# Scales of the down weights: rows copied to all partitions by DMA and applied by GpSimd, instead of rows spread by TensorE and applied by VectorE

## The chip, the cores and the metric

The kernel runs on one core of a Trainium2 chip. The metric is the device time of one execution in microseconds (us). A core has TensorE (PE, with its weight loads PEld), VectorE (DVE), ScalarE (ACT), GpSimd (POOL) and SyncE (SP, which here issues DMAs).

## The reference

Four rounds of cross attention and feed-forward on x (2048 rows of 512). The change lies in the last feed-forward, a gated one with int4-like weights in groups of 128 rows; I = 1792:

```python
def dequantize(imatrix, scales, zeros, group_size, out_dtype):
    rs = jnp.repeat(scales, group_size, axis=0)
    rz = jnp.repeat(zeros, group_size, axis=0)
    return ((imatrix.astype(rs.dtype) - rz.astype(rs.dtype)) * rs).astype(out_dtype)
...
gate = jax.nn.silu(jnp.dot(x, gate_proj))
up = jnp.dot(x, up_proj)
return jnp.dot(gate * up, down_proj)
...
x = x + jnp.tanh(g_ffn[3]) * _L3_ffn_ref(_layernorm(x, axis=-1), ...)
```

`down_w` is 1792x512. Its 14 groups of 128 rows are 14 chunks, and each chunk has one row of 512 zeros and one row of 512 scales, the same for all its 128 rows.

## The kernel before

`gated_phase` is the last stage of the kernel. Its work is cut into 4 passes (n, 512 rows of x each) of 14 steps (c, 128 columns of the hidden width each), 56 steps s in all. A step makes the gate and up partial products (`partial`, four k for GATE and four for UP, two matmuls each into one of four PSUM banks of `ring`), evacuates the even k on ScalarE and the odd k on VectorE, adds the two halves on GpSimd (`add_parts`), takes silu on ScalarE, multiplies on VectorE (`product`, tile `hf`), splits the result into two bf16 parts (`h_high_part` on ScalarE, `h_low` on GpSimd), and two steps later multiplies with the down weights (`down`, 12 matmuls into `out`).

Pass 0 also makes the weights. While step c runs, chunk c+1 is prepared: for gate, up and down TensorE spreads the chunk's row of zeros over 128 partitions with one matmul against a column of `pick` (`zero`), and VectorE subtracts it from the integers (`centre`). For the down weights alone a second matmul spreads the row of scales (`scale`), VectorE multiplies with it (`scaled`, tile `w_f`), and ScalarE and GpSimd split the product in two bf16 parts (`down_high`, `down_low`). The rows of scales are made ready once at the start of the stage: they are split in three bf16 parts so that the matmul gives them in full precision, by two casts and two SCALAR_TENSOR_TENSORs on VectorE that depend on each other. SyncE loads the integers of chunk c, 768 KB, into one of two slots once chunk c-2 is centred.

All spread rows and partial products take turns in the four banks, in the order of a list. An item waits until the item four places before it is evacuated, and every engine works strictly in its own order:

```python
order += [("part", s, GATE, k) for k in range(KC)] + [("zero", c + 1, 0)] * more
order += [("part", s, UP, k) for k in range(2)] + [("zero", c + 1, 1)] * more
order += [("part", s, UP, k) for k in range(2, KC)] + [("zero", c + 1, 2), ("scale", c + 1)] * more
```

`more` holds in steps 0 to 12 of pass 0. From step 3 to 11 of a pass the next pass's rows are normalized too: `moments` and GpSimd's `norm` in steps 3, 5, 7, 9, `normalized` (tile `f_tiles`) in steps 4, 6, 8, 10, transposes (`turn`, `turned_low`) in steps 5, 7, 9, 11.

Of the kernel before, what the change touches and what calls it, by code (L numbers as in the profile page):

```python
# [3048 lines left out]
def gated_buffers(env):  # L3049

    words = env.staged.tile
    slots = words[:, W3_AT:W3_AT + 2 * 3 * D].bitcast(I32).rearrange("p (k u c) -> p k u c", k=2, u=3)
    zeros = words[0:3 * C3, ROWS3_AT:ROWS3_AT + D].bitcast(I32)
    scales = words[0:3 * C3, ROWS3_AT + D:ROWS3_AT + 2 * D]
    return slots, zeros, scales


def gated_prefetch(nc, env, d, sp):

    slots, zeros, scales = gated_buffers(env)  # L3060
    sp.dma_start(zeros, d["f3_zeros"]).then_inc(env.f3_in, 16)
    sp.dma_start(scales, d["f3_scales"]).then_inc(env.f3_in, 16)
    for k in range(2):
        sp.dma_start(slots[:, k].rearrange("p u c -> p (u c)"), d["f3_w"][:, k, :]).then_inc(env.f3_w_in[k], 16)


def gated_phase(nc, env, d, out):

    with ExitStack() as ctx:
# [3 lines left out]
        w_int, zeros, scales = gated_buffers(env)  # L3073
# [3 lines left out]
        pick = sb("pick", [K3, K3 + C3], BF16)  # L3077
        pick_f = sb("pick_f", [K3, K3 + C3 + 2])
        zero_rows = sb("zero_rows", [K3, D], BF16)
        scale_parts = [sb(f"scale_parts{i}", [K3, D], BF16) for i in range(3)]  # L3080
        s_cols = sb("s_cols", [P, C3, 2, KC])
        centred = sb("centred", [P, D])
# [15 lines left out]
        const_in, const_set, rows_ready, pick_ready, scale_link = map(sem, (  # L3098
            "const_in", "const", "rows_ready", "pick_ready", "scale_link"))
# [46 lines left out]
        def _(pool):  # L3146
# [17 lines left out]

            def down_low(c):
# [4 lines left out]
            for t in range(ST):  # L3170
                norm(t)
            for s in range(STEPS):
# [8 lines left out]
                add_parts(s, UP)  # L3181
            h_low(STEPS - 1)

        @block.tensor
        def _(pe):
# [9 lines left out]
            def zero(c, u):  # L3195
# [4 lines left out]
                                 start=True, stop=True).then_inc(ring_full, 1)  # L3200

            def scale(c):
                key = ("scale", c)
                if c == 0:
                    pe.wait_ge(scale_link, 5)
                wait_bank(pe, key)
                nc.tensor.matmul(bank(key)[:], pick[:, K3 + c:K3 + c + 1].broadcast_to([K3, P]), scale_parts[2][:],  # L3207
# [35 lines left out]
            scale(0)  # L3243
            for s in range(STEPS + LAG):
# [25 lines left out]
                if more:  # L3270
                    zero(c + 1, 2)
                    scale(c + 1)
# [6 lines left out]
        def _(act):  # L3279
# [26 lines left out]
            def down_high(c):  # L3306
                act.wait_ge(dve_out, count["scale", c])
# [25 lines left out]
        def _(dve):  # L3333
# [28 lines left out]
            def centre(c, u):  # L3362
# [4 lines left out]
                target = wgu[:, c, u, :] if u < 2 else centred[:]  # L3367
                nc.vector.tensor_tensor(target, w_int[:, c % 2, u, :], bank(key)[:], ALU.subtract).then_inc(dve_out, 1)  # L3368

            def scaled(c):  # L3370
                key = ("scale", c)
                dve.wait_ge(ring_full, at[key] + 1)
                dve.wait_ge(dve_out, count["zero", c, 2])
                if c >= 2:
                    dve.wait_ge(w_ready, c - 1)
                nc.vector.tensor_tensor(w_f[:, c % 2, :], centred[:], bank(key)[:], ALU.mult).then_inc(dve_out, 1)
# [24 lines left out]
            for t in range(ST):  # L3401
# [3 lines left out]
                if t == 0:  # L3405
                    dve.wait_ge(env.f3_in, 32)
                    nc.vector.tensor_copy(zero_rows[:], zeros).then_inc(rows_ready, 1)
                if t == 1:
                    dve.wait_ge(const_in, 32)
                    nc.vector.tensor_copy(pick[:], pick_f[:, 0:K3 + C3]).then_inc(pick_ready, 1)  # L3410
# [4 lines left out]
            for p in range(2):  # L3415
                nc.vector.tensor_copy(scale_parts[p][:], scales).then_inc(scale_link, 1)
                dve.wait_ge(scale_link, 2 * p + 1)
                target = scales if p == 0 else scale_parts[2][:]
                nc.vector.scalar_tensor_tensor(target, scale_parts[p][:], pick_f[:, K3 + C3 + p:K3 + C3 + p + 1], scales,
                                               ALU.mult, ALU.add).then_inc(scale_link, 2 if p else 1)  # L3420
                dve.wait_ge(scale_link, 2 * p + 2)
            centre(0, 2)
            scaled(0)
            for s in range(STEPS):
# [21 lines left out]
                if more:  # L3446
                    centre(c + 1, 2)
                    scaled(c + 1)
# [48 lines left out]
def layouts(inputs, np):  # L3497
# [41 lines left out]
                                  for n in ("w1", "w3")], 1)  # L3539
# [14 lines left out]
    out["f3_scales"] = np.concatenate([i["L3_ffn_down_s"]] * 3)  # L3554
    out["f3_cols"] = np.stack([i[f"L3_ffn_{n}_s"].reshape(KC, C3, P).transpose(2, 1, 0) for n in ("gate", "up")], 2)
    col = lambda cond: np.where(cond, 1.0, 0.0).astype(np.float32)
    row = np.arange(3 * C3)
    out["f3_pick"] = np.concatenate([np.eye(3 * C3, dtype=np.float32), col(row[:, None] % C3 == np.arange(C3)),
                                     -col(row[:, None] >= C3), -col(row[:, None] >= 2 * C3)], 1)
# [17 lines left out]
```

## Time and profile before

| | |
|---|---|
| median of 3 runs | 2565.33 us (2562.86 to 2568.36) |
| profiled execution, its own time | 2563.48 us |
| its span, first to last instruction | 2561.7 us |
| mean granted TensorE clock | 0.954 |
| PE busy | 2297.3 us (90%) |
| DVE busy | 1867.6 us (73%) |
| ACT busy | 1299.2 us (51%) |
| POOL busy | 1115.1 us (44%) |

The profiled execution lies 1.85 us under the median. Positions in the trace are microseconds from the start of the span. The gated stage runs from about 2163 to 2562. Busy shares are means over stages with different limits, so what a change in one stage is worth is read in that stage.

### The profile page before, as it was taken

How to read it: one execution, taken by the hardware profiler on the slowest of the kernel's cores; microseconds unless marked ns; L12 is line 12 of the kernel's file. 1: busy time of each engine (PE TensorE's matmuls, PEld its weight loads, DVE VectorE, ACT ScalarE, POOL GpSimd, SP SyncE). 2: the span in 40 equal slices, each digit the busy share in tenths (PEclk: the TensorE clock that was granted, in tenths of full speed). 3: DMA queues.
4: the chain of work that ended last, by engine and by line, in shares of the span. 5: the costliest groups of instructions: out<-in, count | busy, mean ns of one | idle time of the engine just before them, and what ended most of it. 6: DMA issues, size and time to landing. Idle time of an engine off the chain costs nothing. (4 is left out here: it accounts for less than half of the span.)

```text
span 2561.7 us, 42487 instructions
## 1 busy us (share of the span) xinstructions
PE 2297.3 (90%) x16315; PEld 1262.2 (49%) x16496; DVE 1867.6 (73%) x3042; ACT 1299.2 (51%) x2523; POOL 1115.1 (44%) x914
## 2 busy tenths in 40 slices
PE   5899999999999999778868987668999996999999
PEld 3455555555555555445544544324444443334444
DVE  6667676767676766557757997948888884887765
ACT  5544444444444444335533444546777773556665
POOL 5323232423232321213334443655665653566665
PEclk8999999999999999889978999879999997999999
DMA  5010101010101000010010001010000000310000
GB/s 198 17 42 1 42 2 42 1 42 2 42 1 42 1 34 1 27 59 18 18 59 10 5 5 32 1 40 26 18 26 18 21 10 2 99 58 9 17 17 17
DMA packets 27545, 71.92 MB, mean 28 GB/s; under 512 B 3218, under 2 KB 12050, under 8 KB 25548
## 3 DMA queue, kind: packets, MB, share of 16 engines
q1 hardware_dynamic: 27340, 69.14, 7.8%
q8 instruction: 134, 2.20, 0.4%
q14 instruction: 71, 0.58, 0.1%
HBM read 63.89 MB, written 4.19 MB: 27 GB/s over the span
## 5 line engine op out<-in xcount | busy, mean ns | idle before, releaser
L456 PE MATMUL a_ring<-a_w,a_ot 128*128 128x512 bf16 x1504 | 336.1, 380 | 2.0 <-issue 0.3
L380 PE MATMUL a_ring<-x_high,a_w 128*128 128x512 bf16 x961 | 297.1, 380 | 1.5
L3383 DVE SCALAR_TENSOR_TENSOR f_part<-f_ring,f_s_cols,f_part 128x512 f32<-128x512 f32 x224 | 167.8, 749 | 91.6 <-ACT f_part L3293 87.5
L300 POOL TENSOR_TENSOR a_q_r<-a_q_se,a_minus_half 128x16 f32<-128x16 f32 x32 | 92.8, 2900 | 324.6 <-DVE a_q_se L721 324.6
L3220 PE MATMUL f_ring<-f_xt,f_wgu 128*128 128x512 bf16 x877 | 231.1, 383 | 3.1 <-ACT f_part L3293 0.7
L456 PEld LDWEIGHTS a_ring<-a_w,a_ot 128*128 128x128 bf16 x1536 | 145.8, 98 | 174.1 <-issue 8.3
L3293 ACT ACTIVATE f_part<-f_ring,f_s_cols 128x512 f32<-128x512 f32 x224 | 153.2, 685 | 120.4 <-PE f_ring L3220 120.4
L3157 POOL TENSOR_TENSOR f_part<-f_part 128x512 f32<-128x512 f32 x112 | 159.3, 1423 | 120.4 <-DVE f_part L3383 120.4
L380 PE MATMUL a_ring<-x_low,a_w 128*128 128x512 bf16 x512 | 194.6, 380 | 1.9 <-issue 0.2
L543 ACT ACTIVATE a_sc<-a_sc 128x1024 f32<-128x1024 f32 x32 | 33.8, 1057 | 317.3 <-DVE a_sc L666 317.3
L3233 PE MATMUL f_out<-f_wd,f_h 128*128 128x512 bf16 x657 | 178.7, 380 | 4.4 <-POOL f_h L3162 3.2
L364 PE MATMUL a_ring<-a_w,ctx_high 128*128 128x256 bf16 x1024 | 172.7, 276 | 6.3 <-DVE x_res L727 5.4
L291 POOL TENSOR_TENSOR a_sc<-a_sc,a_rden 128x1024 f32<-128x1024 f32 x32 | 60.8, 1901 | 261.9 <-DVE a_rden L673 261.9
L2664 POOL TENSOR_TENSOR a_qe<-a_qe,a_rqsum 128x1024 f32<-128x1024 f32 x64 | 121.7, 1902 | 121.5 <-DVE a_rqsum L2972 121.5
L380 PEld LDWEIGHTS a_ring<-x_high,a_w 128*128 128x128 bf16 x1024 | 100.4, 98 | 120.2 <-issue 7.4
L684 DVE TENSOR_TENSOR a_q<-a_ring,a_q 128x512 bf16<-128x512 f32 x128 | 88.2, 689 | 86.5 <-ACT a_q L537 85.8
L364 PE MATMUL a_ring<-a_w,ctx_low 128*128 128x256 bf16 x512 | 140.9, 275 | 0.0
L3220 PEld LDWEIGHTS f_ring<-f_xt,f_wgu 128*128 128x128 bf16 x896 | 85.9, 98 | 109.2 <-issue 6.4
L536 ACT ACTIVATE a_q_sq<-a_ring 128x512 f32<-128x512 f32 x128 | 76.5, 598 | 122.1 <-PE a_ring L380 122.1
L2951 DVE TENSOR_REDUCE a_nmax<-a_k 128x2 f32<-128x1024 f32 x64 | 78.3, 1223 | 62.4 <-PE a_k L2711 62.3
L364 PEld LDWEIGHTS a_ring<-a_w,ctx_high 128*128 128x128 bf16 x1024 | 98.6, 99 | 32.8 <-DVE x_res L727 14.7
L688 DVE TENSOR_TENSOR a_q_sq<-a_q_sq 128x512 bf16<-128x512 f32 x128 | 113.3, 885 | 0.0
(390 smaller groups left out, 5485.2 us busy)
## 6 DMA issues: line engine op xcount, KB each, us to landing
staged<-in_w SPq DMA_DIRECT2D x7, 2560.0 KB, 9.1
staged<-in_f_w SPq DMA_DIRECT2D x14, 768.0 KB, 4.2
x_res<-in_x SPq DMA_DIRECT2D x4, 1024.0 KB, 13.5
e_c_f<-in_ctx SPq DMA_DIRECT2D x8, 512.0 KB, 3.8
last_rows_f<-in_ctx SPq DMA_DIRECT2D x16, 256.0 KB, 3.1
last_ct<-in_ctxT SPq DMA_DIRECT2D x16, 256.0 KB, 2.8
out_x<-x_res SPq DMA_DIRECT2D x16, 256.0 KB, 2.0
a_w<-in_ctxT SPq DMA_DIRECT2D x3, 1024.0 KB, 13.0
```

The source lines that it names most:

```text
L300: nc.gpsimd.tensor_tensor(q_r[:], q_se[:], minus_half[:], ALU.pow).then_inc(rq_ready, 1)
L364: last = nc.tensor.matmul(out[:, j * KVCOLS:(j + 1) * KVCOLS], env.ct[a][:, c, t * P:(t + 1) * P], wg[b][:, WKV0 + c * KVCOLS:WKV0 + (c + ...
L380: last = nc.tensor.matmul(out[:], wg[a][:, cols:cols + HD0], env.xt[b][:, c, (k % NS) * W:(k % NS + 1) * W], start=(c == 0 and i == 0), st ...
L456: last = nc.tensor.matmul(out[:], ot[a][:, h, t * P:(t + 1) * P], wg[b][:, WO0 + h * D:WO0 + (h + 1) * D], start=(h == 0 and i == 0), stop ...
L684: nc.vector.tensor_tensor(q[1][:, :, h, :], bank(n, k, QI + h)[:].rearrange("p (b s) -> p b s", s=S), q[0][:, :, h, :], ALU.subtract)\
L688: nc.vector.tensor_tensor(q_sq16[1][:, :, h, :], q_sq[:, h % 2], q_sq16[0][:, :, h, :], ALU.subtract).then_inc(sq_ready, 1)
L2664: nc.gpsimd.tensor_tensor(e, e, rqsum[:, n].unsqueeze(3).broadcast_to([P, 2, H3, HD3]), ALU.mult)\
L3157: nc.gpsimd.tensor_tensor(part[:, s % 2, i, 0, :], part[:, s % 2, i, 0, :], part[:, s % 2, i, 1, :], ALU.add).then_inc(summed, 1)
L3220: last = nc.tensor.matmul(bank(key)[:], wgu[:, c, i, k * P:(k + 1) * P], xt[p][:, n % 2, k, :], start=(p == 0), stop=(p == 1))
L3233: last = nc.tensor.matmul(out_ps[t][:], h[a][:, s % 3, t * P:(t + 1) * P], wd[b][:, c, :], start=(c == 0 and p == 0), stop=(c == C3 - 1 an ...
L3293: nc.scalar.activation(part[:, s % 2, i, k // 2, :], bank(key)[:], ACT.Copy, scale=s_cols[:, c, i, k:k + 1]).then_inc(act_out, 1)
L3383: nc.vector.scalar_tensor_tensor(acc, bank(key)[:], s_cols[:, s % C3, i, k:k + 1], acc, ALU.mult, ALU.add).then_inc(dve_out, 1)
```

## The change

The matmul that spreads a row of scales, and VectorE's multiplication with it, are gone, as is the splitting of the scales into three parts at the start. Instead SyncE loads each chunk's row of scales from DRAM to all 128 partitions (256 KB written, in f32) into one of two slots of `scale_rows`, and GpSimd multiplies (`down_scale`), after its second addition of the step before. `centred` gets two slots. The load of the integers now stands behind the load of the row in SyncE's queue, and both wait for `down_scale` of two chunks before. The zeros are spread as they were.

```diff
-        order = [("turn", t) for t in range(ST)] + [("zero", 0, u) for u in range(3)] + [("scale", 0)]
+        order = [("turn", t) for t in range(ST)] + [("zero", 0, u) for u in range(3)]
...
-            order += [("part", s, UP, k) for k in range(2, KC)] + [("zero", c + 1, 2), ("scale", c + 1)] * more
+            order += [("part", s, UP, k) for k in range(2, KC)] + [("zero", c + 1, 2)] * more
...
+            def load_rows(c):
+                sp.dma_start(scale_rows[:, c % 2], d["f3_scales"][c:c + 1, :].broadcast_to([P, D]))\
+                    .then_inc(rows_in[c % 2], 16)
+
+            load_rows(0)
+            load_rows(1)
             for c in range(2, C3):
+                sp.wait_ge(down_scaled, c - 1)
+                load_rows(c)
                 sp.wait_ge(dve_out, count["zero", c - 2, 2])
...
+            def down_scale(c):
+                pool.wait_ge(rows_in[c % 2], 16 * (c // 2 + 1))
+                pool.wait_ge(dve_out, count["zero", c, 2])
+                if c >= 2:
+                    pool.wait_ge(w_high, c - 1)
+                nc.gpsimd.tensor_tensor(w_f[:, c % 2, :], centred[:, c % 2, :], scale_rows[:, c % 2, :], ALU.mult)\
+                    .then_inc(down_scaled, 1)
...
                 add_parts(s, UP)
+                if n == 0 and c + 1 < C3:
+                    down_scale(c + 1)
...
             def down_high(c):
-                act.wait_ge(dve_out, count["scale", c])
+                act.wait_ge(down_scaled, c + 1)
...
-            for p in range(2):
-                nc.vector.tensor_copy(scale_parts[p][:], scales).then_inc(scale_link, 1)
-                dve.wait_ge(scale_link, 2 * p + 1)
-                target = scales if p == 0 else scale_parts[2][:]
-                nc.vector.scalar_tensor_tensor(target, scale_parts[p][:], pick_f[:, K3 + C3 + p:K3 + C3 + p + 1], scales,
-                                               ALU.mult, ALU.add).then_inc(scale_link, 2 if p else 1)
-                dve.wait_ge(scale_link, 2 * p + 2)
             centre(0, 2)
-            scaled(0)
...
                 if more:
                     centre(c + 1, 2)
-                    scaled(c + 1)
```

On VectorE, at the start of the stage, these are the instructions from the first centred weights to the end of step 0 before the change (`f_wgu` and `f_centred` are the outputs of `centre`, `f_w_f` of `scaled`, `f_part` of `partial`):

```order
L3368 TENSOR_TENSOR f_wgu<-staged,f_ring 128x512 x2
L3416 CAST f_scale_parts<-staged 42x512
L3419 SCALAR_TENSOR_TENSOR staged<-f_scale_parts,f_pick_f,staged 42x512
L3416 CAST f_scale_parts<-staged 42x512
L3419 SCALAR_TENSOR_TENSOR f_scale_parts<-f_scale_parts,f_pick_f,staged 42x512
L3368 TENSOR_TENSOR f_centred<-staged,f_ring 128x512
L3376 TENSOR_TENSOR f_w_f<-f_centred,f_ring 128x512
L3383 SCALAR_TENSOR_TENSOR f_part<-f_ring,f_s_cols,f_part 128x512 x2
L3368 TENSOR_TENSOR f_wgu<-staged,f_ring 128x512
L3383 SCALAR_TENSOR_TENSOR f_part<-f_ring,f_s_cols,f_part 128x512
```

The same place after the change:

```order
L3379 TENSOR_TENSOR f_wgu<-staged,f_ring 128x512 x2
L3379 TENSOR_TENSOR f_centred<-staged,f_ring 128x512
L3386 SCALAR_TENSOR_TENSOR f_part<-f_ring,f_s_cols,f_part 128x512 x2
L3379 TENSOR_TENSOR f_wgu<-staged,f_ring 128x512
L3386 SCALAR_TENSOR_TENSOR f_part<-f_ring,f_s_cols,f_part 128x512
L3379 TENSOR_TENSOR f_wgu<-staged,f_ring 128x512
L3386 SCALAR_TENSOR_TENSOR f_part<-f_ring,f_s_cols,f_part 128x512
L3379 TENSOR_TENSOR f_centred<-staged,f_ring 128x512
```

Four instructions at the start and one in each chunk are gone, and nothing has come in their place.

On GpSimd, steps 1 to 3 of pass 0 before (`f_part` is `add_parts`, `f_h` is `h_low`, `f_wd` is `down_low`, `f_rstd` is `norm`):

```order
L3157 TENSOR_TENSOR f_part<-f_part 128x512 x2
L3162 TENSOR_TENSOR f_h<-f_hf,f_h 128x512
L3167 TENSOR_TENSOR f_wd<-f_w_f,f_wd 128x512
L3157 TENSOR_TENSOR f_part<-f_part 128x512 x2
L3162 TENSOR_TENSOR f_h<-f_hf,f_h 128x512
L3167 TENSOR_TENSOR f_wd<-f_w_f,f_wd 128x512
L3152 TENSOR_TENSOR f_rstd<-f_var_eps,f_minus_half 128x1
```

And the same stretch after:

```order
L3178 TENSOR_TENSOR f_w_f<-f_centred,f_scale_rows 128x512
L3165 TENSOR_TENSOR f_part<-f_part 128x512
L3170 TENSOR_TENSOR f_h<-f_hf,f_h 128x512
L3183 TENSOR_TENSOR f_wd<-f_w_f,f_wd 128x512
L3165 TENSOR_TENSOR f_part<-f_part 128x512
L3178 TENSOR_TENSOR f_w_f<-f_centred,f_scale_rows 128x512
L3165 TENSOR_TENSOR f_part<-f_part 128x512
L3170 TENSOR_TENSOR f_h<-f_hf,f_h 128x512
L3183 TENSOR_TENSOR f_wd<-f_w_f,f_wd 128x512
L3160 TENSOR_TENSOR f_rstd<-f_var_eps,f_minus_half 128x1
```

The multiplication stands between the last addition of one step and the first of the next.

## Rows read from the trace of the kernel before

**Rows 1.** Busy: start:end, us, PE, PEld, DVE, ACT, POOL (x), PEclk, DMA, GB/s

```profile
2178.00:2285.00 107.00, 101.06 (x401) 36.73 (x408) 94.49 (x140) 58.36 (x94) 61.41 (x54) 0.96 0.28 89
2286.00:2373.00 87.00, 86.11 (x402) 40.16 (x408) 61.32 (x99) 56.49 (x90) 60.01 (x48) 1.00 0.04 13
```

**Rows 2.** VectorE in order of time, start of the stage: start, duration, instruction

```profile
2172.99 1.27 DVE L3368 TENSOR_TENSOR f_wgu<-staged,f_ring 128x512 bf16<-128x512 int32 x2
...
2176.70 0.69 DVE L3368 TENSOR_TENSOR f_centred<-staged,f_ring 128x512 f32<-128x512 int32 x1
```

**Rows 3.** TensorE in order of time, same place; idle time before it in brackets

```profile
2176.73 0.60 PE L3207 MATMUL f_ring<-f_scale_parts,f_pick 42*128 42x512 bf16 x1 [3.62 <-DVE f_scale_parts L3419]
2177.66 3.19 PE L3220 MATMUL f_ring<-f_xt,f_wgu 128*128 128x512 bf16 x7 [0.34 <-DVE f_centred L3368]
```

**Rows 4.** Busy time by stretch, where the granted clock rises

```profile
2180.00:2182.00 2.00, 2.00 (x6) 0.39 (x4) 1.10 (x2) 1.21 (x2) 0.27 (x1) 0.50 0.46 190
2182.00:2184.00 2.00, 2.00 (x8) 0.55 (x6) 1.05 (x3) 0.96 (x2) 2.00 (x2) 0.93 0.00 0
```

**Rows 5.** VectorE in order of time, step 2 of pass 0

```profile
2197.57 0.75 DVE L3383 SCALAR_TENSOR_TENSOR f_part<-f_ring,f_s_cols,f_part 128x512 f32<-128x512 f32 x1 [1.53 <-ACT f_part L3293]
...
2198.85 1.36 DVE L3391 TENSOR_TENSOR f_hf<-f_sg,f_part 128x512 f32<-128x512 f32 x1
...
2202.22 0.68 DVE L3368 TENSOR_TENSOR f_centred<-staged,f_ring 128x512 f32<-128x512 int32 x1
2202.99 0.69 DVE L3376 TENSOR_TENSOR f_w_f<-f_centred,f_ring 128x512 f32<-128x512 f32 x1
2203.93 0.75 DVE L3383 SCALAR_TENSOR_TENSOR f_part<-f_ring,f_s_cols,f_part 128x512 f32<-128x512 f32 x1 [0.25 <-ACT f_part L3293]
```

**Rows 6.** TensorE in order of time, end of step 2 of pass 0

```profile
2200.98 0.39 PE L3199 MATMUL f_ring<-f_zero_rows,f_pick 42*128 42x512 bf16 x1
2201.53 0.39 PE L3207 MATMUL f_ring<-f_scale_parts,f_pick 42*128 42x512 bf16 x1 [0.16 <-DVE f_wgu L3368]
2201.85 0.82 PE L3233 MATMUL f_out<-f_wd,f_h 128*128 128x512 bf16 x3
```

**Rows 7.** GpSimd in order of time, steps 2 and 3 of pass 0

```profile
2198.40 1.27 POOL L3157 TENSOR_TENSOR f_part<-f_part 128x512 f32<-128x512 f32 x1 [2.65 <-DVE f_part L3383]
2200.95 1.15 POOL L3162 TENSOR_TENSOR f_h<-f_hf,f_h 128x512 bf16<-128x512 f32 x1 [1.29 <-ACT f_h L3304]
...
2203.18 1.27 POOL L3157 TENSOR_TENSOR f_part<-f_part 128x512 f32<-128x512 f32 x1
2206.27 1.26 POOL L3157 TENSOR_TENSOR f_part<-f_part 128x512 f32<-128x512 f32 x1 [1.81 <-DVE f_part L3383]
...
2211.05 0.55 POOL L3152 TENSOR_TENSOR f_rstd<-f_var_eps,f_minus_half 128x1 f32<-128x1 f32 x1
```

**Rows 8.** VectorE in order of time, steps 6 to 10 of pass 0

```profile
2236.25 1.15 DVE L3351 TENSOR_SCALAR f_tiles<-x_res,f_mv,f_rstd 128x512 f32<-128x512 f32 x1
...
2246.85 0.75 DVE L3383 SCALAR_TENSOR_TENSOR f_part<-f_ring,f_s_cols,f_part 128x512 f32<-128x512 f32 x1 [0.53 <-ACT f_part L3293]
...
2263.47 0.75 DVE L3383 SCALAR_TENSOR_TENSOR f_part<-f_ring,f_s_cols,f_part 128x512 f32<-128x512 f32 x1 [0.53 <-ACT f_part L3293]
```

**Rows 9.** The line of `product`: ns min/median/max, first and last start

```profile
L3391 DVE TENSOR_TENSOR f_hf<-f_sg,f_part x56: 679/682/1378, 2190.1 to 2551.9; 128x512 f32<-128x512 f32 x56
```

**Rows 10.** VectorE in order of time, an attention stage

```profile
626.57 1.18 DVE L688 TENSOR_TENSOR a_q_sq<-a_q_sq 128x512 bf16<-128x512 f32 x1
```

**Rows 11.** GpSimd in order of time, the same place

```profile
626.05 1.16 POOL L283 TENSOR_TENSOR a_w<-staged,a_w 128x512 bf16<-128x512 f32 x1
627.15 1.07 POOL L281 CAST a_w<-staged 128x512 bf16<-128x512 f32 x1
```

**Rows 12.** DMA issues: count, KB each, median us to landing

```profile
staged<-in_f_w SPq DMA_DIRECT2D x14, 768.0 KB, 4.2
...
last_rows_f<-in_ctx SPq DMA_DIRECT2D x16, 256.0 KB, 3.1
```

More of the change, by code:

```diff
@@ L3053, in gated_buffers @@
     zeros = words[0:3 * C3, ROWS3_AT:ROWS3_AT + D].bitcast(I32)
-    scales = words[0:3 * C3, ROWS3_AT + D:ROWS3_AT + 2 * D]
-    return slots, zeros, scales
+    return slots, zeros
 def gated_prefetch(nc, env, d, sp):
-    slots, zeros, scales = gated_buffers(env)
+    slots, zeros = gated_buffers(env)
     sp.dma_start(zeros, d["f3_zeros"]).then_inc(env.f3_in, 16)
-    sp.dma_start(scales, d["f3_scales"]).then_inc(env.f3_in, 16)
     for k in range(2):
@@ L3072, in gated_phase @@
         ps = lambda n, shape: ctx.enter_context(nc.psum_tensor(f"f3_{n}", shape, F32))
-        w_int, zeros, scales = gated_buffers(env)
+        w_int, zeros = gated_buffers(env)
         K3 = 3 * C3
@@ L3076, in gated_phase @@
         wd = [sb(f"wd{part}", [P, C3, D], BF16) for part in range(2)]
-        pick = sb("pick", [K3, K3 + C3], BF16)
-        pick_f = sb("pick_f", [K3, K3 + C3 + 2])
+        pick = sb("pick", [K3, K3], BF16)
+        pick_f = sb("pick_f", [K3, K3])
         zero_rows = sb("zero_rows", [K3, D], BF16)
-        scale_parts = [sb(f"scale_parts{i}", [K3, D], BF16) for i in range(3)]
+        scale_rows = sb("scale_rows", [P, 2, D])
         s_cols = sb("s_cols", [P, C3, 2, KC])
-        centred = sb("centred", [P, D])
+        centred = sb("centred", [P, 2, D])
         w_f = sb("w_f", [P, 2, D])
@@ L3097, in gated_phase @@
         out_ps = [ps(f"out{t}", [P, D]) for t in range(ST)]
-        const_in, const_set, rows_ready, pick_ready, scale_link = map(sem, (
-            "const_in", "const", "rows_ready", "pick_ready", "scale_link"))
+        const_in, const_set, rows_ready, pick_ready, down_scaled = map(sem, (
+            "const_in", "const", "rows_ready", "pick_ready", "down_scaled"))
+        rows_in = [sem(f"rows_in{k}") for k in range(2)]
         ring_full, act_out, dve_out, turned_high = map(sem, ("ring_full", "act_out", "dve_out", "turned_high"))
@@ L3171, in _ @@
                 norm(t)
+            down_scale(0)
             for s in range(STEPS):
@@ L3199, in zero @@
                 nc.tensor.matmul(bank(key)[:], pick[:, i:i + 1].broadcast_to([K3, P]), zero_rows[:],
[L3200 to L3207, printed above, removed]
                                  start=True, stop=True).then_inc(ring_full, 1)
@@ L3242, in _ @@
                 zero(0, u)
-            scale(0)
             for s in range(STEPS + LAG):
@@ L3271, in _ @@
                     zero(c + 1, 2)
-                    scale(c + 1)
                 if back:
@@ L3366, in centre @@
                 dve.wait_ge(ring_full, at[key] + 1)
-                target = wgu[:, c, u, :] if u < 2 else centred[:]
+                if u == 2 and c >= 2:
+                    dve.wait_ge(down_scaled, c - 1)
+                target = wgu[:, c, u, :] if u < 2 else centred[:, c % 2, :]
                 nc.vector.tensor_tensor(target, w_int[:, c % 2, u, :], bank(key)[:], ALU.subtract).then_inc(dve_out, 1)
[L3370 to L3376, printed above, removed]
             def partial(s, i, k):
@@ L3405, in _ @@
                 if t == 0:
-                    dve.wait_ge(env.f3_in, 32)
+                    dve.wait_ge(env.f3_in, 16)
                     nc.vector.tensor_copy(zero_rows[:], zeros).then_inc(rows_ready, 1)
@@ L3409, in _ @@
                     dve.wait_ge(const_in, 32)
-                    nc.vector.tensor_copy(pick[:], pick_f[:, 0:K3 + C3]).then_inc(pick_ready, 1)
+                    nc.vector.tensor_copy(pick[:], pick_f[:]).then_inc(pick_ready, 1)
             for t in range(ST):
@@ L3553, in layouts @@
     out["f3_zeros"] = units("gate_z", "up_z", "down_z").reshape(3 * C3, D)
-    out["f3_scales"] = np.concatenate([i["L3_ffn_down_s"]] * 3)
+    out["f3_scales"] = i["L3_ffn_down_s"]
     out["f3_cols"] = np.stack([i[f"L3_ffn_{n}_s"].reshape(KC, C3, P).transpose(2, 1, 0) for n in ("gate", "up")], 2)
[L3556 to L3559, printed above, removed]
+    out["f3_pick"] = np.eye(3 * C3, dtype=np.float32)
     return {k: np.ascontiguousarray(v) for k, v in out.items()}
```

## The prediction, made before the changed kernel was run

> **What bounds the kernel now.** I read the busy times by stretch first, because the change touches pass 0 of the gated stage alone. Pass 0 takes 107 us and pass 1, with the same 14 steps but no weights to make, 87 us [rows 1]. In pass 1 TensorE is busy 86.11 of 87.00 us: nothing beyond it can be gained there. In pass 0 it is busy 101.06 of 107 and VectorE 94.49 of 107, so each is near its limit, and the 20 us between the passes are what making the weights costs. This also caps what the steps can give back. GpSimd is busy 61.41 us (57%) there.
>
> Then I read the engines in order of time at two places. At the start of the stage, TensorE idles 3.62 us before the spread of the scales, "until VectorE's f_scale_parts", and its first partial product starts at 2177.66 [rows 3]. VectorE meanwhile splits the scales: the first two centrings begin at 2172.99 and end at 2174.26, and the third begins only at 2176.70 [rows 2].
>
> In an ordinary step the period is 7.87 us (GpSimd's first additions start at 2198.40 and 2206.27 [rows 7]). TensorE waits 0.16 us for VectorE before the spread of the scales [rows 6]. VectorE idles 0.25 us and more before it gets ScalarE's half [rows 5]. So no engine sets the period alone: it is a loop. `product` on VectorE leads to U1's evacuation, this frees a bank, TensorE spreads the next rows, goes on to the next step's partials, ScalarE and VectorE evacuate them, and `product` follows.
>
> In this loop `product` takes 1.36 us [rows 5]. Its line's median is 0.682 us and its longest 1.378 [rows 9]. It starts at 2198.85, while GpSimd's addition runs from 2198.40 to 2199.67 [rows 7], and ends 0.54 us after it. GpSimd holds up VectorE's work that reads only SBUF; this is the resource into which the change puts more work.
>
> **The start of the stage.** The first partial needs only the first centring, which ends half-way through the pair that runs from 2172.99, at about 2173.65. The third centring follows at once. TensorE's first partial moves from 2177.66 to about 2173.75: **3.9 us** earlier [rows 2, 3]. What could cut this is the clock: the granted clock is 0.50 of full, that is 1.2 GHz, until about 2182, and 0.93 over the next 2 us [rows 4]. A partial matmul takes 3.19/7 = 0.46 us there [rows 3]. If the clock rises at the same moment as now, the 3.9 us gained are all spent at half speed, and about half of them, 2 us, remain. If it rises sooner than 3.9 us before that moment, since the hole of 3.62 us is gone, up to 1 us more is gained. I take 3.9: as much work at 1.2 GHz as now.
>
> SyncE issues the first two rows of scales behind two small loads at the start; 256 KB land in 3.1 us [rows 12], before 2170, and `down_scale(0)` starts about 2175 on an idle GpSimd. That is hidden.
>
> **The 13 steps that prepare a chunk.** On VectorE `scaled` goes. Centring starts at 2202.22 and `scaled` at 2202.99, a distance of 0.77 us that the wait for its own input is part of; with it gone VectorE has about 0.77 us less to do [rows 5]. On TensorE the item goes: from 2200.98 to 2201.85 there are 0.87 us for two items, and one item without a wait takes 2201.85 - 2201.53 = 0.32 [rows 6], so **0.55 us** less. The other 31 matmuls of the step stay.
>
> GpSimd gains one f32 multiplication of 128x512. The trace has no such one; its addition of the same shape and type takes 1.26 to 1.27 us, and I take 1.27 [rows 7]. The bounds are the 1.15 of the bf16 output below, and above 1.27 + 0.54 = 1.81, if a VectorE instruction like `product` gets in first each time. It now idles 1.29 us (waiting for the ScalarE half of h) and 1.81 us (waiting for VectorE) in a 7.87 us step, and the work comes exactly where the 1.81 stand. Its own loop becomes 7.87 - 1.81 + 1.27 = 7.33 us: **0.54** shorter. So an ordinary step gives 0.55 by TensorE and 0.54 by GpSimd; the two nearly meet, and the five ordinary steps (0, 1, 2, 11, 12) give 2.7.
>
> Steps 3 to 10 have the next rows' normalization. Two of them take 16.62 us (2246.85 to 2263.47 [rows 8]). VectorE saves 2x0.77 = 1.54. GpSimd's floor there is 2x7.33 + 0.55 for `norm` [rows 7], and about 0.45 because `normalized` gets in between (below): 15.66, a saving of 0.96. Between 0.48 and 0.77 a step I take 0.6. It can pass GpSimd's floor, because the 1.29 us idle closes when GpSimd is late: `product` then runs before the addition and h is ready behind it. Eight such steps give 4.8. All steps: 2.7 + 4.8 = 7.5, a mean of 0.58.
>
> **Contention.** What does a VectorE instruction do that meets two GpSimd instructions in a row? In the attention stage one starts at 626.57 [rows 10], GpSimd's runs until 627.21, and GpSimd's next, a cast, is up at 627.15 [rows 11]. VectorE's ends at 627.75, and the cast at 628.22, so VectorE went in between and waited for one only. `product` therefore waits for one instruction as now, and `normalized`, 1.15 us now behind the addition [rows 8], meets `down_low` or the addition, not both. I charge nothing. The Trainium skill (SBUF — State Buffer, section "SBUF: two separate sides") says that VectorE and GpSimd share a port pair as an exclusive lock, held for the whole instruction, the later one fully blocked. By that rule more GpSimd work can only block VectorE more, which speaks against the change; by it alone, one more blocked stretch of 1.27 us in each of the 13 steps would turn the sum into a loss. The rows on `product` agree with a lock; whether the queue behind it matters is the slower rival.
>
> **Waits added.** SyncE loads chunk c's integers only after `down_scale(c-2)`. In the step of rows 5 the centring ends at 2202.90, the addition at 2204.45, and the multiplication would end at 2205.7: 2.8 us later, and 0.4 for the row's issue. Landing takes 4.2 us, and with the 256 KB ahead 1.4 more at the same rate [rows 12]. So the integers land 8.8 us after the centring. They are needed two steps after the centring that follows the evacuation at 2197.57, which is 5.33 - 0.68 us before that point [rows 5]: 2 x 7.33 - 4.65 = 10.0 us after it. Some 1.2 us of cover remain. Behind a late load stand VectorE's centrings and all its evacuations, and TensorE waits for those. ScalarE's `down_high` waits for the multiplication ahead of U0's evacuation; it ends within 0.5 us of when ScalarE comes there, in time ScalarE idles.
>
> **Sum.** 3.9 + 7.5 = 11.4. Against the profiled execution, 2563.48 - 11.4 = 2552.1; it lies 1.85 under the median, so against the median **2553.9 us**.
>
> **Rivals.**
> - *GpSimd becomes the bound and its lateness spreads.* Against: the idle of 1.29 us that closes when GpSimd is late. For: additions already start late behind `down_low` [rows 7]. The steps would give 0.15 each, 2, and the start 3.9: 2559.4. Chance 0.13.
> - *Larger gain.* GpSimd is no limit, VectorE's 0.77 counts in every step (10.0), and the clock rises early (5): 2565.3 - 15 = 2550.3. Chance 0.15.
> - *The loads come late.* Should a row read 128 times from one place in DRAM be much slower than 3.1 us, the cover of 1.2 is gone. Twelve loads, each about 1 us too late, cancel the gain: 2565. Chance 0.06.
> - *Slower: `product` waits for `down_scale` and the addition behind it.* If GpSimd kept the ports across the two, 13 x 1.27 = 16.5 us would come in: 2565.3 - 11.4 + 16.5 = 2570. It decides from 0.88 us a step. Against it stands the cast of rows 11. Chance 0.07.
> - My forecast: 0.59.
>
> **Range and chances.** The forecast's own range is 2549 to 2559 (start 2 to 5, steps 0.3 to 0.77). With the two rivals beside it, 2547 to 2562, which leaves out the last two and a little. A change of 0.2%, 5.1 us, is what a measurement of this kernel can tell from none. Faster by more (below 2560.2): forecast and larger gain nearly whole, half of the first rival: 0.80. Same: 0.12. Slower: 0.08.
>
> **What would show it.** Right: the first partial matmul 3.9 us earlier, 7 to 8 us less for the 13 steps of pass 0; no wait of TensorE for scales; `down_scale` at 1.27 us, and GpSimd's 1.81 us of idle nearly gone; `product` still at most 1.38. Wrong: `product` or `normalized` above 2 us, VectorE's centring waiting for a DMA, step periods above 7.6, or a longer stretch at 1.2 GHz.

## The result, and the profile after

The changed kernel takes 2555.36 us (median of 6 runs, 2553.87 to 2556.22), the kernel before 2564.10 us (6 runs, 2562.77 to 2568.36). The ratio is 0.9963 [0.9953, 0.9973]: faster by 0.37%, and the medians lie 8.7 us apart. The prediction was 2553.9 in 2547 to 2562. The profiled execution took 2554.55 us with a span of 2552.8, 8.9 us under the span of before.

To find the 8.9 us I measure the gated stage in three pieces. G0 to G3 and U0 to U3 are the four gate and the four up partial products of a step. *Stage start* is VectorE's first BATCH_NORM_STATS2 of the stage, *first partial* TensorE's first recorded gate matmul. The *steps* are the distances between VectorE's evacuations of G3 (the second of the four each step has), from step 0 to step 13.

| | before | after | difference | predicted |
|---|---|---|---|---|
| stage start | 2163.32 | 2163.58 | +0.26 | 0 |
| stage start to first partial | 14.34 | 10.82 | -3.52 | -3.9 |
| steps 0 and 1 | 16.67 | 16.32 | -0.35 | -1.1 |
| step 2 | 7.87 | 7.31 | -0.56 | -0.55 |
| steps 3 to 10 | 65.90 | 61.85 | -4.05 | -4.8 |
| steps 11 and 12 | 16.18 | 15.47 | -0.71 | -1.1 |
| the 13 steps together | 106.62 | 100.95 | -5.67 | -7.5 |

Together this is 0.26 - 3.52 - 5.67 = -8.9 us, the whole difference of the spans. Pass 1 is unchanged. Busy time by stretch (start:end, us, PE, PEld, DVE, ACT, POOL, PEclk, DMA, GB/s), against [rows 1]:

```profile
2175.00:2276.00 101.00, 95.96 (x389) 35.82 (x394) 84.50 (x128) 58.50 (x94) 77.28 (x67) 0.96 0.45 125
2277.00:2364.00 87.00, 86.06 (x401) 40.15 (x409) 61.44 (x98) 56.29 (x90) 61.95 (x49) 1.00 0.04 13
```

Pass 0 is 6 us shorter. GpSimd is now busy 77% of it instead of 57%, VectorE 84% instead of 88%.

The start of the stage, VectorE and then TensorE in order of time, against [rows 2, 3]:

```profile
2173.24 1.28 DVE L3379 TENSOR_TENSOR f_wgu<-staged,f_ring 128x512 bf16<-128x512 int32 x2
2174.43 0.68 DVE L3379 TENSOR_TENSOR f_centred<-staged,f_ring 128x512 f32<-128x512 int32 x1
```

```profile
2171.90 1.46 PE L3218 MATMUL f_ring<-f_zero_rows,f_pick 42*128 42x512 bf16 x3
2174.40 3.19 PE L3231 MATMUL f_ring<-f_xt,f_wgu 128*128 128x512 bf16 x7 [1.04 <-DVE f_wgu L3379]
```

TensorE's idle of 3.62 us is 1.04 here. The group behind it shows 7 matmuls; in e2 and e3, below, it shows all 8, and the idle is 0.66. The third centring follows the second at once, as predicted.

Steps 3 and 4, VectorE's G3 and `product` and GpSimd, against [rows 5, 7]:

```profile
2201.26 0.75 DVE L3386 SCALAR_TENSOR_TENSOR f_part<-f_ring,f_s_cols,f_part 128x512 f32<-128x512 f32 x1 [0.76 <-ACT f_part L3302]
2202.55 1.36 DVE L3394 TENSOR_TENSOR f_hf<-f_sg,f_part 128x512 f32<-128x512 f32 x1
...
2208.59 0.75 DVE L3386 SCALAR_TENSOR_TENSOR f_part<-f_ring,f_s_cols,f_part 128x512 f32<-128x512 f32 x1 [0.47 <-ACT f_part L3302]
2209.26 0.69 DVE L3379 TENSOR_TENSOR f_wgu<-staged,f_ring 128x512 bf16<-128x512 int32 x1
2209.87 1.81 DVE L3394 TENSOR_TENSOR f_hf<-f_sg,f_part 128x512 f32<-128x512 f32 x1
```

```profile
2207.40 1.28 POOL L3165 TENSOR_TENSOR f_part<-f_part 128x512 f32<-128x512 f32 x1
2208.63 1.28 POOL L3178 TENSOR_TENSOR f_w_f<-f_centred,f_scale_rows 128x512 f32<-128x512 f32 x1
2209.86 1.27 POOL L3165 TENSOR_TENSOR f_part<-f_part 128x512 f32<-128x512 f32 x1
2212.42 1.16 POOL L3170 TENSOR_TENSOR f_h<-f_hf,f_h 128x512 bf16<-128x512 f32 x1 [1.29 <-ACT f_h L3313]
```

The distance from step 3 to step 4 is 2208.59 - 2201.26 = 7.33. GpSimd runs without a gap from 2207.40 to 2211.13 and then idles 1.29 us, exactly as before the change. The next two rows are groups by line (count, ns min/median/max, first and last start): the multiplication takes the 1.27 us that I took for it, and `product` reaches 1.81, once, in step 4 (its 11 others of steps 1 to 12 take 1.16 to 1.48). The third is the waits in pass 0 (engine and tile, waited for, us in total, times, longest): the 1.29 us comes 12 times.

```profile
L3178 POOL TENSOR_TENSOR f_w_f<-f_centred,f_scale_rows x14: 1262/1267/1285, 2175.3 to 2278.2; 128x512 f32<-128x512 f32 x14
...
L3394 DVE TENSOR_TENSOR f_hf<-f_sg,f_part x56: 679/682/1811, 2186.6 to 2543.0; 128x512 f32<-128x512 f32 x56
```

```profile
POOL f_h L3170 <- ACT f_h L3313: 15.5, 12, 1.3
...
ACT f_wd L3317 <- POOL f_w_f L3178: 9.3, 10, 1.5
```

DMA issues (KB each, median us to landing), against [rows 12]: the integers land in 6.3 us instead of 4.2, and no VectorE wait for a DMA appears in pass 0.

```profile
staged<-in_f_w SPq DMA_DIRECT2D x14, 768.0 KB, 6.3
...
f_scale_rows<-in_f_scales SPq DMA_DIRECT2D x14, 256.0 KB, 4.7
```

### The profile page after: what moved, and what is told of

Same layout as the page of the kernel before. It is cut to its first block and busy times, and to the rows that moved or that the text cites. A ratio compares the mean times of both kernels' runs of the same rounds, so it can differ in the third digit from the quotient of the medians.

```text
span 2552.8 us, 42478 instructions
## 1 busy us (share of the span) xinstructions
PE 2293.4 (90%) x16302; PEld 1262.1 (49%) x16482; DVE 1854.7 (73%) x3024; ACT 1299.1 (51%) x2523; POOL 1133.0 (44%) x928
```

## The experiments

Each was run in 5 rounds against the kernel before, whose median was 2564.24, 2563.92, 2563.39 and 2563.06 us in the four groups (e1 to e4, e5 to e8, e9 to e11, e12). *Pair* is steps 8 and 9 together. *Stage* is the span less the stage start, which itself lay between 2161.7 and 2165.6 although nothing ahead of it differs; so a comparison within 2 us goes by the stage and its pieces.

| | median us | ratio to before | stage | steps 0, 1 | step 2 | pair | 13 steps |
|---|---|---|---|---|---|---|---|
| before | 2564.10 | | 398.4 | 16.67 | 7.87 | 16.62 | 106.6 |
| after | 2555.36 | 0.9963 [0.9953, 0.9973] | 389.2 | 16.32 | 7.31 | 15.59 | 101.0 |
| e1 VectorE multiplies | 2562.72 | 0.9993 [0.9984, 1.0002] | 397.2 | 16.29 | 7.32 | 17.72 | 108.9 |
| e2 light multiplication | 2553.24 | 0.9961 [0.9947, 0.9974] | 388.3 | 16.29 | 7.32 | 15.48 | 100.1 |
| e3 table early | 2551.37 | 0.9949 [0.9936, 0.9963] | 386.5 | 13.29 | 7.54 | 15.60 | 98.2 |
| e4 product first | 2547.96 | 0.9933 [0.9920, 0.9947] | 382.6 | 14.00 | 7.32 | 15.08 | 96.3 |
| e5 multiply in the idle | 2560.41 | 0.9988 [0.9979, 0.9997] | 395.0 | 16.41 | 7.59 | 16.51 | 105.6 |
| e6 = e3 + e4 | 2546.60 | 0.9939 [0.9926, 0.9953] | 381.3 | 12.71 | 7.32 | 15.07 | 95.0 |
| e7 = e6 + e5 | 2555.51 | 0.9965 [0.9954, 0.9977] | 390.3 | 14.59 | 7.51 | 16.36 | 102.9 |
| e8 before, e3 + e4 | 2552.76 | 0.9960 [0.9947, 0.9974] | 388.3 | 13.26 | 7.54 | 15.67 | 98.5 |
| e9 late high | 2554.80 | 0.9968 [0.9956, 0.9980] | 389.2 | 16.31 | 7.32 | 15.59 | 100.9 |
| e10 = e6 + late high | 2545.96 | 0.9932 [0.9919, 0.9946] | 381.8 | 13.21 | 7.35 | 15.08 | 95.5 |
| e11 = e7 + late high | 2547.62 | 0.9942 [0.9928, 0.9955] | 382.7 | 13.26 | 7.32 | 15.08 | 95.5 |
| e12 = e5 + late high | 2555.01 | 0.9972 [0.9960, 0.9984] | 389.3 | 16.28 | 7.32 | 15.49 | 100.1 |

**e1: the rows by DMA, the multiplication on VectorE.**

```diff
-                nc.gpsimd.tensor_tensor(w_f[:, c % 2, :], centred[:, c % 2, :], scale_rows[:, c % 2, :], ALU.mult)\
+                nc.vector.tensor_tensor(w_f[:, c % 2, :], centred[:, c % 2, :], scale_rows[:, c % 2, :], ALU.mult)\
                     .then_inc(down_scaled, 1)
...
                 if more:
                     centre(c + 1, 2)
+                    down_scale(c + 1)
```

> Half of the change: the rows of scales come by DMA and no matmul spreads them, but the multiplication stays on VectorE, where it now reads two SBUF tiles. Theory A (TensorE's item and the start gave most; what VectorE was relieved of counts only in steps 3 to 10): the start keeps its 3.5 us, the ordinary steps about 0.5 each, steps 3 to 10 nothing, since VectorE has its 0.77 us back: about 6 us under the kernel before, 2558 to 2559. Rival (TensorE's 0.55 counts in all steps, VectorE had room): 9 us under it, as the whole change. Second rival (the multiplication now waits for GpSimd's ports): it takes up to 1.9 us instead of 0.69 each time, and the gain falls under 3 us.

The second rival came true: 1.5 us of gain, with an interval that takes in no change. The start was gained, step 2 fell to 7.32, but pairs grew by 1.1 us against before. VectorE's multiplication and GpSimd's addition at one place, in order of time:

```profile
2226.52 1.68 DVE L3375 TENSOR_TENSOR f_w_f<-f_centred,f_scale_rows 128x512 f32<-128x512 f32 x1
```

```profile
2226.38 1.27 POOL L3165 TENSOR_TENSOR f_part<-f_part 128x512 f32<-128x512 f32 x1
```

With both inputs in SBUF it meets the addition and ends 0.55 us behind it; `scaled`, with one input in PSUM, took 0.69 [rows 5]. Its line reads 693/1669/1772 ns (min/median/max), so more than half of the 14 pay. Of the 3.5 us gained at the start the steps give 2.3 back: without the move to GpSimd the rows by DMA are worth next to nothing.

**e2: GpSimd multiplies 8 columns of 512.** It leaves the other columns of the down weights out (a constant stands there).

```diff
-                nc.gpsimd.tensor_tensor(w_f[:, c % 2, :], centred[:, c % 2, :], scale_rows[:, c % 2, :], ALU.mult)\
+                nc.gpsimd.tensor_tensor(w_f[:, c % 2, 0:8], centred[:, c % 2, 0:8], scale_rows[:, c % 2, 0:8], ALU.mult)\
```

> The changed kernel with GpSimd's multiplication cut to 8 of 512 columns; the rest of w_f holds a constant, so the down weights are left out of the computation. Theory A (after the change GpSimd's own loop sets steps 3 to 10: additions, the 1.29 us wait, two subtractions, the multiplication): these steps get shorter by 0.2 to 0.4 us each and the time falls by 2 to 4 us. Rival (VectorE's and TensorE's loop through product sets them, and GpSimd only just keeps up): the two-step period stays at 15.5 and the time within 0.5 us of the changed kernel.

The multiplication takes 0.205 us (median), 1.06 less, and the 13 steps give 0.9 us in all, less than the 2 to 4 us of theory A. The medians lie 2.1 us apart, the stages 0.9. Of the 0.9 us step 4 gives 0.41 and each later pair 0.1. So GpSimd's multiplication costs little, and something else holds the pair at 15.48.

**e3: ScalarE's table early.**

```diff
+            act.wait_ge(const_set, 1)
+            nc.scalar.activation(early[:], minus_half[:], ACT.Silu)
             for t in range(ST):
                 turned(t)
```

> The changed kernel with one silu on a 128x1 tile as ScalarE's first work of the stage, so that the 1.28 us table load lies in its idle time. Theory (the first two steps gave almost nothing because the table load, which TensorE waits out, and the stretch at 1.2 GHz behind it set them): steps 0 and 1 lose 1.3 to 3 us and the clock does not fall again after 2188; time 1.5 to 3 us under the changed kernel. Rival (they are slow because the clock is still low and the pipeline fills): nothing changes, within 0.3 us.

In the changed kernel ScalarE loads the table for silu at the start of its step 1, within the distance from step 0 to step 1. TensorE idles 0.98 us behind it, then 0.93 us more for VectorE, and the granted clock falls to 0.50 (ScalarE and TensorE in order of time, then busy time by stretch):

```profile
2182.75 1.28 ACT L3307 ACT_TABLE_LOAD   x1
```

```profile
2185.31 0.60 PE L3231 MATMUL f_ring<-f_xt,f_wgu 128*128 128x512 bf16 x2 [0.98 <-ACT f_part L3302]
...
2188.72 0.39 PE L3218 MATMUL f_ring<-f_zero_rows,f_pick 42*128 42x512 bf16 x1 [0.93 <-DVE f_part L3386]
```

```profile
2188.00:2190.00 2.00, 0.98 (x3) 0.38 (x4) 1.92 (x3) 1.21 (x2) 1.26 (x2) 0.82 0.79 323
2190.00:2192.00 2.00, 2.00 (x6) 0.67 (x5) 1.38 (x3) 1.21 (x2) 2.00 (x2) 0.50 0.11 36
```

In e3 the load lies at 2162.39, ahead of the stage's work, and the same stretches run at full clock:

```profile
2188.00:2190.00 2.00, 2.00 (x11) 0.75 (x8) 1.11 (x3) 1.35 (x3) 2.00 (x3) 1.00 0.29 116
2190.00:2192.00 2.00, 2.00 (x10) 0.65 (x10) 2.00 (x3) 1.07 (x2) 2.00 (x2) 1.00 0.03 6
```

Steps 0 and 1 are 3.0 us shorter, as the theory had it: 1.42 in step 0, about the load itself, and 1.61 in step 1, where the clock no longer falls. Step 2 gives 0.2 back, so the stage is 2.8 us shorter (the medians 4.0). The kernel before has the same dip (0.51 at 2194 to 2196), so this cost is in both kernels and the change could not take it away. The load is not the only cause of the dip, as e4 shows.

**e4: product first.**

```diff
+                if s:
+                    product(s - 1)
                 if more:
                     centre(c + 1, 0)
                 if n and c == 1:
                     add_out(tile - 2 * ST)
-                if s:
-                    product(s - 1)
```

> The changed kernel with product ahead of the first centring on VectorE, as it stands in passes 1 to 3. Theory (product is held up by GpSimd's addition, which starts while VectorE centres): product takes 0.68 instead of 1.36 us, GpSimd's first addition 1.65 instead of 1.27 and its idle of 1.29 us goes; VectorE and GpSimd both have 0.6 us more, TensorE with 31 matmuls becomes the bound; 0.25 to 0.4 us a step, 3 to 5 us in all. Rival (the centring that now comes later frees its bank later, and TensorE waits for it): no gain or up to 2 us slower.

`product` now starts ahead of the addition and takes its 0.68; the addition takes 1.65 instead, and GpSimd's part of h follows at once. VectorE, then GpSimd, in order of time:

```profile
2208.50 0.68 DVE L3394 TENSOR_TENSOR f_hf<-f_sg,f_part 128x512 f32<-128x512 f32 x1
```

```profile
2208.66 1.65 POOL L3165 TENSOR_TENSOR f_part<-f_part 128x512 f32<-128x512 f32 x1 [0.46 <-DVE f_part L3386]
2210.28 1.15 POOL L3170 TENSOR_TENSOR f_h<-f_hf,f_h 128x512 bf16<-128x512 f32 x1
```

Pairs take 15.08, and TensorE is busy 97.59 of 100 us. The gain is larger than the 3 to 5 us expected: 7.4 us by the medians, 6.6 by the stage. Of the 6.6 us, steps 0 and 1 give 2.3, steps 2 to 12 give 2.4, and the three later passes 0.65 each. Those passes have no centring, but in their step 1 `product` stood behind `add_out`; that step falls from 6.69 to 6.04.

In steps 0 and 1 the table load is where it was, TensorE still idles 0.98 us behind it, and yet the clock stays up (ScalarE in order of time, then busy time by stretch; no stretch of 2 us from 2182 to 2200 is under 1.00). So the dip of the changed kernel needed both, the load and `product`'s late place:

```profile
2184.31 1.28 ACT L3307 ACT_TABLE_LOAD   x1
```

```profile
2190.00:2192.00 2.00, 2.00 (x10) 0.82 (x10) 1.77 (x4) 1.35 (x3) 2.00 (x3) 1.00 0.61 245
```

In the other steps the idle of 1.29 us was of the kernel's own making: `product` waited for the addition, ended 0.55 behind it, and ScalarE's h followed. An addition that starts later moves `product` by as much, and the idle never closes. The edit makes `product` both shorter and earlier (it no longer stands behind the centring); how much each gives was not told apart.

**e5: the multiplication in GpSimd's idle.**

```diff
                 add_parts(s, GATE)
+                if n == 0:
+                    down_scale(c)
...
-                if n == 0 and c + 1 < C3:
-                    down_scale(c + 1)
+                if n == 0:
+                    down_low(c)
```

The multiplication of chunk 0 ahead of the steps goes, and `down_low(c)` moves from behind `h_low` to behind the second addition. On ScalarE, `down_high(c)` moves from ahead of U0's evacuation to behind `h_high_part` and ahead of U2's, and SyncE loads the integers ahead of the row, without waiting for the multiplication.

> The changed kernel with GpSimd's multiplication moved: chunk c is multiplied in step c behind the step's first addition, where GpSimd idles 1.29 us before its part of h, instead of behind the second addition of step c-1. The splitting follows it (ScalarE's behind its half of h, GpSimd's behind the second addition), and the integers are loaded ahead of the row, no longer behind the multiplication. Theory: in the steps with normalization GpSimd's own loop is the bound (15.58 us for two steps), partly because that idle stays open. Filled, two such steps take about 15.1 to 15.3 us and the four pairs give 1 to 2 us; ordinary steps stay at 7.32, since TensorE bounds them. Total 1 to 2 us under the change. Rival: GpSimd's part of h comes later behind the multiplication and the down matmuls wait for it; pairs stay at 15.6 or grow, total same as the change or up to 3 us above it.

It cost 5 us against the change: my theory fell, and the loss is larger than the rival's 3 us. GpSimd's part of h did follow without a gap, yet steps grew, ordinary ones to 7.59 and pairs to 16.51. e12 below shows why.

**e6: table and product together.**

> The changed kernel with two edits that were each run alone: ScalarE's table for silu is loaded by a small activation at the start of the stage, and product stands ahead of the step's first evacuation on VectorE. Theory: both act on the pause of TensorE in the first steps, so they add up only in part. Table alone gave 4.0 us under the change, product alone 7.4, of which 2.3 us lie in the first two steps, where the table gives 3.0. I expect the first two steps to take about 13.3 us together (16.3 in the change), two steps with normalization 15.1, and a total 8 to 10 us under the change, 2545 to 2547. Rival: with product first TensorE never pauses long enough for the clock to fall, so the table's early load brings nothing more: total as product alone, 2548.

The total is as the theory had it, 8.8 us under the change. Steps 0 and 1 take 12.71, 1.3 less than with product alone. The rival was right on the clock, which already stays up in e4, but not on the gain: the 1.3 us lie in step 0 (7.72 to 6.30), about the length of the load.

**e7: all three.**

> The three edits together: early table, product first, and GpSimd's multiplication behind the first addition. Theory: with product first GpSimd's idle before h is closed already and TensorE sets the step at 7.32 us, so moving the multiplication gives nothing: within 1 us of the kernel with the other two edits. Rival: the multiplication now stands ahead of GpSimd's part of h with no idle left for it; h comes 1.3 us later and steps grow by 0.3 us or more, total 3 us or more above the kernel with the other two.

The rival in size (8.9 us above e6), not in cause. ScalarE and then VectorE in order of time show another queue:

```profile
2209.09 0.63 ACT L3317 ACTIVATE f_wd<-f_w_f 128x512 bf16<-128x512 f32 x1 [1.38 <-POOL f_w_f L3179]
2209.63 1.44 ACT L3302 ACTIVATE f_part<-f_ring,f_s_cols 128x512 f32<-128x512 f32 x2
...
2217.09 0.63 ACT L3317 ACTIVATE f_wd<-f_w_f 128x512 bf16<-128x512 f32 x1 [1.66 <-POOL f_w_f L3179]
```

```profile
2210.40 0.75 DVE L3388 SCALAR_TENSOR_TENSOR f_part<-f_ring,f_s_cols,f_part 128x512 f32<-128x512 f32 x1 [1.76 <-PE f_ring L3231]
```

ScalarE waits 1.38 us, elsewhere up to 1.66 us, for the multiplication, and U2's evacuation stands behind it: it starts at 2209.63 and takes 0.67. VectorE's evacuation of U3 adds to ScalarE's half and starts at 2210.40, when that is done. The profile puts its 1.76 us down to TensorE, but TensorE's matmuls for U3 had ended before 2209; the wait is for ScalarE. Both banks come free late.

**e9 to e12: `down_high` behind U2's evacuation** ("late high"), in the changed kernel, in e6, e7 and e5. The edit is shown as it stands in e7 and e5; in the other two `down_high` comes from ahead of U0's evacuation:

```diff
-                    if n == 0:
-                        down_high(c)
                     partial(s, UP, 2)
+                    if n == 0:
+                        down_high(c)
```

> The changed kernel with one edit on ScalarE: its part of the split of the down weights, which waits for GpSimd's multiplication (up to 1.5 us, 11 times), stands behind the evacuation of U2, the last of the step, instead of ahead of U0's. In the changed kernel two steps with normalization take 15.58 us and never less. Theory: the loop that sets them is addition, product (which the shared port holds back until the addition has ended), h, and GpSimd's part of h 1.29 us after the addition; ScalarE's wait lies beside it, so the pairs stay at 15.4 to 15.6 and the total within 1 us of the change. Rival: ScalarE's wait delays the bank of U0 and with it the step; then the four pairs fall towards 15.1 and the total by 1.5 to 2.5 us.

> The kernel with early table and product first, and ScalarE's part of the split behind the evacuation of U2. Theory: TensorE sets every step there (7.32 us, pairs of 15.08), so nothing is gained: within 1 us of the kernel without this edit (2546.6). Rival: GpSimd's part of the split comes later behind it, its additions slip, and the steps grow by 0.1 us or more, total 1.5 us or more above.

> The kernel with early table, product first and GpSimd's multiplication behind the first addition, which came out 8.9 us above the one without the last of these edits, now with ScalarE's part of the split behind the evacuation of U2. Theory: what cost the 8.9 us is ScalarE's wait of 1.4 to 1.7 us for the multiplication ahead of that evacuation; with it gone steps return from 7.5 and 8.05 to 7.32, pairs to 15.1, total 2546 to 2548. Rival: the cost is that GpSimd's part of h comes one multiplication (1.26 us) later and TensorE's down products wait for it; then the steps stay above 7.5 and the total at 2553 or more.

> The changed kernel with GpSimd's multiplication behind the first addition, as in the run that came out 5 us slower than the change (ordinary steps 7.59, two steps with normalization 16.52), and now ScalarE's part of the split behind the evacuation of U2. Product stays where it is. Theory: the 5 us came from ScalarE's wait for the multiplication (0.5 us a step) ahead of that evacuation, as with product first; without it ordinary steps return to 7.32 and two steps with normalization to 15.1 to 15.6, total at or up to 1.5 us under the change (2554 to 2556). Rival: here, with product behind the addition, GpSimd's part of h comes too late whatever ScalarE does; then ordinary steps stay at 7.5 or more and the total at 2558 or more.

All four theories held. From step 2 to step 12, e11 takes the same steps as e6, and e12 none longer than the changed kernel, so the growth in e7 and e5 came from ScalarE's queue. By the medians e11 regains 7.9 of e7's 8.9 us, and e12 the whole 5 us of e5. In e9 nothing moves: in the changed kernel ScalarE's waits (9.3 us in all) lie beside the loop. e12 has GpSimd's idle filled and takes the same steps as e2 with hardly any multiplication (100.1, pairs 15.49 and 15.48): with either, GpSimd is out of the loop, and `product` behind the addition holds the rest. Its total gains nothing, because the last chunk's multiplication now falls into step 13, which takes 6.96 instead of 6.04, in e11 too. In e12 `product` goes in between the addition and the multiplication, and the multiplication takes 1.73 (VectorE, then GpSimd, in order of time):

```profile
2208.92 1.36 DVE L3393 TENSOR_TENSOR f_hf<-f_sg,f_part 128x512 f32<-128x512 f32 x1
```

```profile
2208.47 1.27 POOL L3165 TENSOR_TENSOR f_part<-f_part 128x512 f32<-128x512 f32 x1
2209.68 1.73 POOL L3178 TENSOR_TENSOR f_w_f<-f_centred,f_scale_rows 128x512 f32<-128x512 f32 x1
```

**e8: the kernel before with e3's and e4's edits.**

> The kernel before, without the change, with the same two edits (early table, product first). It tells whether the change keeps its worth where TensorE alone sets the steps. Theory: the matmul that spreads the scales costs TensorE 0.55 us in each of 13 steps (7.1 us), and the start 3.5 us; so this kernel comes out about 10.7 us above the changed kernel with the two edits, 2555 to 2558, steps of 7.87 us. Rival: the change's gain came from loops through VectorE and GpSimd that the two edits shorten as well; then the two kernels lie 5 us or less apart.

It lies between the two expectations: 6.2 us above e6 by the medians, 7.0 by the stage, of which 3.5 are the start and 3.5 the steps. Pairs take 15.67 against 15.07, step 2 takes 7.54 against 7.32. TensorE in order of time, the place of [rows 6]:

```profile
2196.95 0.39 PE L3200 MATMUL f_ring<-f_zero_rows,f_pick 42*128 42x512 bf16 x1
2197.18 0.38 PE L3208 MATMUL f_ring<-f_scale_parts,f_pick 42*128 42x512 bf16 x1
2197.49 0.82 PE L3234 MATMUL f_out<-f_wd,f_h 128*128 128x512 bf16 x3
```

The two spreads take 2197.49 - 2196.95 = 0.54 instead of 0.87. With TensorE as the bound one more item costs 0.22 us in step 2, and 0.29 us a step over steps 3 to 10. The other 0.33 of "0.55 less" was waiting, which the change removes and `product` first removes as well.

## Why the prediction was right in its result, and where its steps missed

- **The total was closer than the gain.** The result is 1.5 us above the forecast, but the gain was 8.7 us by the medians where 11.4 were predicted. The sum went from 2565.33, the median of 3 runs before; with 6 runs that median is 2564.10, and these 1.2 us made up for part of the miss. That is luck.
- **The start, 3.9 predicted, 3.52 measured.** The mechanism was right. I took the first partial before at 2177.66; that group has 7 matmuls where e8 shows 8 (2176.65, x8, 13.96 us after its stage start), so one record was missing and the true start was about 2177.28. After the change the same holds (10.82 with x7, 10.44 where the first matmul is recorded, as in e1 to e4). At 2174.02 corrected, it lies where it was predicted to within 0.3 us; the distance before was shorter. The clock did as assumed: the stretch 2178 to 2180 has 0.74, before 2182 to 2184 had 0.93 [rows 4], so it rose about as much earlier as the work began.
- **Ordinary steps, 0.55 each.** Step 2 gave 0.56 and step 12 gave 0.59. The size was right; what it is made of was read as one item's work, and e8 shows 0.22 of work and 0.33 of waiting. The caution that GpSimd's own loop nearly meets it (7.33) was not what mattered: e2 has the same 7.32, and it is TensorE's own time there.
- **Steps 0 and 1, 1.1 predicted, 0.35 measured.** They are not ordinary steps. The table load, TensorE's idle behind it, `product`'s late place and the fall of the clock set them (e3, e4), and they are in both kernels. I had looked at step 2 and extended it.
- **Steps 3 to 10, 0.6 each predicted, 0.51 measured** (4.05 in all). This is the step that failed in its reasoning: "the 1.29 us idle closes when GpSimd is late: `product` then runs before the addition". It never did. `product` stayed behind the addition, up to 1.81 us, and the idle came 12 times at 1.29. The floor of 15.66 that I worked out for GpSimd held in size: in a pair GpSimd idles only twice 1.29 and 0.35 us, and its loop takes the 15.59. That it is the pair's time is a near thing, for another limit lies just below it: e2 and e12 take GpSimd out of the loop and give 0.1 us, e4 turns the order and gives 0.5.
- **Step 11, 0.55 predicted, 0.12 measured** (8.31 to 8.19; step 12 makes 0.59). With TensorE alone as the bound these two take 8.11 + 6.97 = 15.08, a pair like the others (e6), so the long step 11 is only a shift between the two. The sum of the two fell by 0.71, from 16.18 to 15.47; the other 0.39 is given by `product` first (e4, e6).
- **Contention.** `product` waited for one GpSimd instruction only: 1.81 is the whole addition and 0.54 behind it, though the multiplication ended as it began. GpSimd pays in turn: in e12 the multiplication takes 1.73 with `product` between it and the addition, as its rows show. The Trainium skill (SBUF — State Buffer, section "SBUF: two separate sides") counts a VectorE instruction with two SBUF inputs, beside a GpSimd instruction that reads SBUF, among those that the lock holds back; these rows agree, and so does e1, where the multiplication that had one input in PSUM [rows 5] came under the lock by having both in SBUF. The rival by which `product` would wait across two fell.
- **Waits added.** The integers landed in 6.3 us where I had 5.6, the rows in 4.7 us where I had 3.1, and the cover held. ScalarE's wait for the multiplication was up to 1.5 us, not within 0.5; e9 shows that it cost nothing.
- **Signs named in advance.** `down_scale` took its 1.27 us, TensorE waits for no scales, and of GpSimd's idle of 1.81 us 0.35 a pair is left. Two signs missed: the 13 steps gave 5.7 us and not 7 to 8, and `product` reached 1.81 us where at most 1.38 was forecast. The sign "step periods above 7.6" tells nothing: the forecast itself puts a step with normalization at 16.62 / 2 - 0.6 = 7.71.

The four misses (0.4 at the start, 0.75 in steps 0 and 1, 0.75 in steps 3 to 10, 0.4 in steps 11 and 12) make up the 2.2 us between the sum, 3.9 + 7.5, and the 9.2 us that came. Against the sum's own execution that was 2563.48 - 9.2 + 0.26 = 2554.5, as profiled.

## What to carry to other kernels

Where two engines share a port, an idle gap behind their meeting need not be room for more work: it can be made by the order in which they meet, and in steps 2 to 12 turning that order with all the work in place gave 2.4 us (e4), where taking nearly all of the multiplication away gave 0.9 in the 13 steps (e2). Price an item on a loop by its work and its wait apart, since only the work (0.22 of 0.55 us) is still there once another edit has removed the wait. Here the instruction that waits for a slower producer belonged behind the evacuations in its queue: with the multiplication at one and the same place, the loss against e6 was 8.9 us or 1.0 us by ScalarE's place for its reader alone (e7, e11).

The fastest versions have the change, the early table and product first: e10 with 2545.96 us, 0.9932 [0.9919, 0.9946] of before, and e6 with 2546.60. They can't be told apart: by the medians e10 is 0.6 us shorter, by the stage e6 is 0.5 us shorter.

## What the runs showed of the hardware that was not expected

- VectorE's multiplication of 128x512 in f32 took 0.69 us with one input in PSUM and 1.67 us (median) with both in SBUF beside a busy GpSimd (e1).
- A VectorE instruction can get in between two GpSimd instructions that stand back to back: in e12 `product` takes 1.36 us, held behind the addition alone, and the multiplication behind it 1.73 instead of 1.27. Where `product` starts 0.16 us ahead of the addition (e4), it takes its 0.68 us and the addition 1.65 instead of 1.27.
- A table load of 1.28 us on ScalarE made TensorE idle 0.98 us; with a second idle of 0.93 us behind it, a stretch of 2 us at 1.2 GHz followed. Placing the load early gave 3.0 us in two steps, more than twice its own length (e3). With the load in place and `product` first the clock did not fall, and the early load was then worth 1.3 us (e4, e6).
